# A recurrent layer followed by a mixture of experts: more buffers, another order and another loading engine in the last 20 tiles

### What is the reference?

```python
def cell(h, x):
    gi = x @ W_ih + b_ih
    gh = h @ W_hh + b_hh
    i_r, i_z, i_n = jnp.split(gi, 3, axis=-1)
    h_r, h_z, h_n = jnp.split(gh, 3, axis=-1)
    r = jax.nn.sigmoid(i_r + h_r)
    z = jax.nn.sigmoid(i_z + h_z)
    n = jnp.tanh(i_n + r * h_n)
    return (1.0 - z) * n + z * h
...
scores = jnp.einsum('btd,ed->bte', x, Wg)          # x: the hidden states
topk_s, topk_i = jax.lax.top_k(scores, 2)
probs = jax.nn.softmax(topk_s, axis=-1)
...
for e in range(E):                                  # E = 8, hidden width 352
    h = jax.nn.silu(jnp.einsum('btd,hd->bth', x, W1[e])) * jnp.einsum('btd,hd->bth', x, W2[e])
    y = y + w[..., e:e + 1] * jnp.einsum('bth,dh->btd', h, W3[e])
return x_in + y
```

### Which lines change?

In the tail the change
- gives gathered rows four buffers instead of three, transposed rows three instead of two, transposed hidden rows two instead of one, and the halved hidden rows two instead of one;
- places tile 50's down-projection behind B of tile 51; in the other tiles of the tail D of tile j-2 comes after B of tile j, where it stood ahead of B;
- moves the routing of group 30 one step earlier in the recurrence, and with it SyncE's loads for tiles 53 and 54 to step 255 and GpSimd's gather of tile 52 to step 254;
- has ScalarE load `mt` and `tsc` of tiles 55 to 70: those of tile j+2 after the sigmoid of tile j, where SyncE did it after issuing the transposition of tile j;
- lets `take_y` of tile j-2 follow `hidden_hi` of tile j on ScalarE, where it followed the sigmoid;
- makes the ring of scale tables 8 deep instead of 4, with semaphores to match.

```diff
@@ -130,14 +130,15 @@
         ranked = 4 if t < BS * EARLY else 3
-        if g >= 0 and s in (2, ranked):
-            work += [("R1" if s == 2 else "R2", g)]
+        soon = g == LAST - 1
+        if g >= 0 and s in (2 - soon, ranked - soon):
+            work += [("R1" if s == 2 - soon else "R2", g)]
         return work
+    LAST = GROUPS - 1
     main = [b for t in range(T) for b in blocks(t)]
-    LAST = GROUPS - 1
     tail = [("R1", LAST)]
@@ -146,10 +147,12 @@
             tail += [("R2", LAST)]
-        if j - 2 >= MAIN_TILES - 1:
-            tail += [("D0", j - 2), ("D1", j - 2)]
         if j < TILES:
             tail += [("B", j)]
+        if j == MAIN_TILES:
+            tail += [("D0", j - 1), ("D1", j - 1)]
+        elif j - 2 >= MAIN_TILES:
+            tail += [("D0", j - 2), ("D1", j - 2)]
     ROUTED_BEFORE_A, BATCH_BEFORE_B, B_BEFORE_BATCH = {}, {}, {}
@@ -263,15 +266,29 @@
         late = wih[:].rearrange("p a b n -> p (a b n)")
-        xg = (xgt[:, 0:2 * D],) + tuple(late[:, 2 * D * i:2 * D * (i + 1)] for i in range(3))
-        xT = tuple(v.rearrange("p (c t) -> p c t", t=P) for v in (xgt[:, 2 * D:4 * D], late[:, 6 * D:8 * D]))
-        ysc = (ysc_0,) + tuple(late[:, 2 * D * i:2 * D * (i + 1)].bitcast(F32) for i in (4, 5))
+
+        def late_slot(i):
+            return late[:, 2 * D * i:2 * D * (i + 1)]
+
+        xg = (xgt[:, 0:2 * D],) + tuple(late_slot(i) for i in range(4))
+        xT = tuple(v.rearrange("p (c t) -> p c t", t=P) for v in (xgt[:, 2 * D:4 * D],
+                                                                 *(late_slot(i) for i in range(4, 7))))
+        ysc = (ysc_0,) + tuple(late_slot(i).bitcast(F32) for i in (7, 8))
+        hidTs = (hidT,) + tuple(late_slot(i)[:, 0:2 * HB * P].rearrange("p (c t) -> p c t", t=P)
+                                for i in (9, 10))
+        hid16s = (hid16, late_slot(11)[:, 0:2 * HB * P].rearrange("p (i n) -> p i n", i=2))
         def x_slot(j):
-            return 0 if j <= MAIN_TILES else (j - MAIN_TILES) % 2
+            return 0 if j <= MAIN_TILES else 1 + (j - MAIN_TILES - 1) % 3
         def g_slot(j):
-            return 0 if j <= MAIN_TILES else 1 + (j - MAIN_TILES - 1) % 3
+            return 0 if j <= MAIN_TILES else 1 + (j - MAIN_TILES - 1) % 4
+
+        def t_slot(j):
+            return 0 if j < MAIN_TILES else 1 + (j - MAIN_TILES) % 2
+
+        def h_slot(j):
+            return 0 if j < MAIN_TILES else (j - MAIN_TILES) % 2
@@ -524,12 +542,12 @@
             def load_scales(j, v):
-                if j >= 4:
-                    sp.wait_ge(ffn_ops, ffn(j - 4, "DOWN_SCALE"))
+                if j >= RING:
+                    sp.wait_ge(ffn_ops, ffn(j - RING, "DOWN_SCALE"))
                 elif j == 0:
                     sp.wait_ge(etab_made, 2 * E)
-                sp.dma_start(tsc[:, j % 4], etab[:, bass.ds((v >> 5) & 7, 1), :].rearrange("p o n -> p (o n)")
-                             ).then_inc(tsc_loaded[j % 4], 16)
+                sp.dma_start(tsc[:, j % RING], etab[:, bass.ds((v >> 5) & 7, 1), :].rearrange("p o n -> p (o n)")
+                             ).then_inc(tsc_loaded[j % RING], 16)
@@ -539,16 +557,23 @@
                 sp.wait_ge(x_gathered[j % 4], 16 * (j // 4 + 1))
-                if j:
-                    sp.wait_ge(b_mm, j if j <= MAIN_TILES else j - 1)
-                sp.dma_start_transpose(xT[x_slot(j)], xg[g_slot(j)]).then_inc(gathered_turned[j % 2], 16)
+                if j and j <= MAIN_TILES:
+                    sp.wait_ge(b_mm, j)
+                elif j > MAIN_TILES + 3:
+                    sp.wait_ge(b_mm, j - 2)
+                sp.dma_start_transpose(xT[x_slot(j)], xg[g_slot(j)]).then_inc(gathered_turned[j % 4], 16)
...
                 sp.wait_ge(ffn_ops, ffn(j, "HID_LO"))
-                if j:
+                if j and j < MAIN_TILES:
                     sp.wait_ge(d_mm, j)
-                sp.dma_start_transpose(hidT, hid16[:].rearrange("p i n -> p (i n)")).then_inc(hid_turned, 16)
+                elif j >= MAIN_TILES + 2:
+                    sp.wait_ge(d_mm, j - 1)
+                elif j:
+                    sp.wait_ge(pads_made, 1)
+                sp.dma_start_transpose(hidTs[t_slot(j)], hid16s[h_slot(j)][:].rearrange("p i n -> p (i n)")
+                                       ).then_inc(hid_turned[j % 2], 16)
@@ -600,23 +625,25 @@
                             take_up(j + 1)
+                    elif j in (MAIN_TILES + 2, MAIN_TILES + 3) and t == T - 1:
+                        sp.wait_ge(gh_ready, behind_n(t))
+                        take_up(j)
                     elif t == base(j) - 2:
...
             turn_rows(LAST)
-            take_up(MAIN_TILES + 2)
-            for j in range(MAIN_TILES + 1, TILES):
+            turn_gathered(MAIN_TILES + 1)
+            turn_gathered(MAIN_TILES + 2)
+            store_rows(LAST)
+            turn_gathered(MAIN_TILES + 3)
+            for j in range(MAIN_TILES + 4, TILES):
+                if j - 4 >= MAIN_TILES:
+                    turn_hidden(j - 4)
                 turn_gathered(j)
-                if j - 2 >= MAIN_TILES:
-                    turn_hidden(j - 2)
-                if j + 2 < TILES:
-                    if stage(j + 2) == LAST and stage(j + 1) < LAST:
-                        store_rows(LAST)
-                    take_up(j + 2)
-            turn_hidden(TILES - 2)
-            turn_hidden(TILES - 1)
+            for j in range(TILES - 4, TILES):
+                turn_hidden(j)
@@ -632,12 +659,12 @@
                 pool.wait_ge(h_stored, 16 * there)
-                if j - 3 > MAIN_TILES:
-                    pool.wait_ge(gathered_turned[(j - 3) % 2], 16 * ((j - 3) // 2 + 1))
+                if j - 4 > MAIN_TILES:
+                    pool.wait_ge(gathered_turned[j % 4], 16 * (j // 4))
                 elif j > MAIN_TILES:
...
                 elif j:
-                    pool.wait_ge(gathered_turned[(j - 1) % 2], 16 * ((j - 1) // 2 + 1))
+                    pool.wait_ge(gathered_turned[(j - 1) % 4], 16 * ((j - 1) // 4 + 1))
                 else:
@@ -717,26 +744,25 @@
                 for j in range(TILES):
-                    if t == base(j) - 3:
+                    if t == base(j) - 3 or (j == MAIN_TILES + 1 and t == T - 2):
                         pool.wait_ge(gh_ready, behind_n(t))
...
                 g, s = divmod(t - GS, GS)
-                if g >= 0 and s == 5:
+                if g >= 0 and s == 5 - (g == LAST - 1):
                     pool.wait_ge(gh_ready, behind_n(t))
...
                     grow(g)
-                elif g >= 1 and s == 1:
+                elif 1 <= g and s == 1:
                     pool.wait_ge(gh_ready, behind_n(t))
-            gather(MAIN_TILES + 1)
+            gather(MAIN_TILES + 2)
             add_rows(MAIN_TILES - 2)
-            gather(MAIN_TILES + 2)
             gather(MAIN_TILES + 3)
@@ -851,7 +877,7 @@
                 act.wait_ge(a_mm, j + 1)
-                act.wait_ge(tsc_loaded[j % 4], 16 * (j // 4 + 1))
+                act.wait_ge(tsc_loaded[j % RING], 16 * (j // RING + 1))
                 if j:
@@ -863,9 +889,13 @@
                 act.wait_ge(ffn_ops, ffn(j, "UP_SCALE"))
-                if j:
-                    act.wait_ge(hid_turned, 16 * j)
-                S.activation(hid16[:, 0, 0:HE], hid[:], ACT.Copy, scale=hscale[:, 0:1]).then_inc(hid_hi, 1)
+                free = j - 1 if j <= MAIN_TILES else j - 2
+                if j == MAIN_TILES + 1:
+                    act.wait_ge(pads_made, 1)
+                elif free >= 0:
+                    act.wait_ge(hid_turned[free % 2], 16 * (free // 2 + 1))
+                S.activation(hid16s[h_slot(j)][:, 0, 0:HE], hid[:], ACT.Copy, scale=hscale[:, 0:1]
+                             ).then_inc(hid_hi, 1)
@@ -874,6 +904,16 @@
                              ).then_inc(y_taken, 1)
+
+            def take_up(j):
+                g = stage(j)
+                act.wait_ge(list_ready, g + 1)
+                v = act.value_load(tile_list[j:j + 1, g:g + 1], min_val=0, max_val=DUMMY)
+                act.wait_ge(meta_stored, 32 * GROUPS)
+                act.wait_ge(y_added, 16 * (j - RING + 1))
+                act.dma_start(mt[:, j % RING], meta[bass.ds(v * P, P), :]).then_inc(mt_loaded[j % RING], 16)
+                act.dma_start(tsc[:, j % RING], etab[:, bass.ds((v >> 5) & 7, 1), :].rearrange("p o n -> p (o n)")
+                              ).then_inc(tsc_loaded[j % RING], 16)
@@ -922,7 +962,7 @@
                             take_y(j - 1)
-                if t >= GS and t % GS == (4 if t < BS * EARLY else 3):
+                if t >= GS and t % GS == (4 if t < BS * EARLY else 3) - (t // GS == LAST):
                     probabilities(t // GS - 1)
@@ -934,12 +974,16 @@
                 gate_sigmoid(j)
-                if j > MAIN_TILES:
-                    take_y(j - 2)
-                else:
+                if j == MAIN_TILES:
                     probabilities(LAST)
```

(37 more changed lines are left out.)

### Where does the old version spend its time?

The page is one execution under the profiler, slowest core; times in us unless marked ns, Lnnn a source line. Parts: engine busy times, 40 slices in busy tenths (PEclk is TensorE's granted clock), DMA queues, the critical chain, the costliest instruction groups (busy, mean ns, idle before and its releaser), DMA issues.

```text
span 1482.2 us, 86083 instructions
## 1 busy us (share of the span) xinstructions
PE 1356.5 (92%) x36554; PEld 1162.0 (78%) x36554; DVE 1038.8 (70%) x4116; ACT 754.7 (51%) x2145; POOL 408.8 (28%) x850
## 2 busy tenths in 40 slices
PE   2887887799999999999999999999999999988885
PEld 1877787788888888888888888888888888864442
DVE  7787787867776777777777777777777777753332
ACT  6666675544544454454545545454555545433332
POOL 1001212123223232222333323233222323344333
PEclk9999888899999999999999999999999999989998
DMA  8455524234444355444445544444355445446873
GB/s 292 124 142 131 125 71 103 68 50 74 65 68 75 74 74 70 76 70 75 79 74 73 75 62 74 74 79 78 62 74 79 72 72 79 71 85 120 126 105 51
DMA packets 264567, 129.44 MB, mean 87 GB/s; under 512 B 206975, under 2 KB 239743, under 8 KB 264192
## 3 DMA queue, kind: packets, MB, share of 16 engines
q1 hardware_dynamic: 246240, 90.30, 34.3%
q0 software_dynamic: 17952, 33.64, 12.5%
HBM read 59.12 MB, written 35.72 MB: 64 GB/s over the span
## 4 chain that ended last, share of the span: by engine, by line
PE 74%; DVE 12%; DMA 6%; issue 4%; SPq 1%; ACT 1%; POOL 1%; DVEq 0%; POOLq 0%; ACTq 0%
PE gn_bank L1362 12%; PE gz_ps L1362 12%; PE b_ps L1384 8%; PE gi_ps L1384 8%; PE y_ps L1428 7%; PE a_ps L1415 7%; PE gr_ps L1353 6%; PE b_ps L1415 6%; PE gr_ps L1347 6%; DVE wexp L1031 2%; DMA out_y<-work,mt 1%; DMA out_y<-wih,mt 1%; DMA xgt<-wih 1%; DVE npre L1061 1%; DMA work<-hid 1%
## 5 line engine op out<-in xcount | busy, mean ns | idle before, releaser
L1362 PE MATMUL gz_ps<-hlog,whh 128*128 128x32 f16 x8192 | 247.5, 177 | 10.2 <-issue 10.2
L1362 PE MATMUL gn_bank<-hlog,whh 128*128 128x32 f16 x8192 | 246.7, 177 | 3.0 <-issue 2.9
L1362 PEld LDWEIGHTS gz_ps<-hlog,whh 128*128 128x128 f16 x8192 | 225.3, 96 | 11.9 <-issue 11.3
L1362 PEld LDWEIGHTS gn_bank<-hlog,whh 128*128 128x128 f16 x8192 | 225.0, 96 | 4.1 <-issue 3.8
L654 POOL DMA_INDIRECT out_y<-work,mt x57 | 93.4, 1639 | 477.0 <-PE gz_ps L1362 388.1
L839 ACT ACTIVATE rs<-rpre,sc 128x64 f32<-128x64 f32 x256 | 88.6, 346 | 190.5 <-DVE rpre L1048 190.1
L1347 PEld LDWEIGHTS gr_ps<-hlog,whh 128*128 128x128 f16 x4096 | 130.6, 96 | 57.6 <-DVE hlog L1076 33.5
L1428 PE MATMUL y_ps<-wexp,work 128*128 x639 | 161.4, 386 | 11.2 <-DMA work<-hid 10.5
L1347 PE MATMUL gr_ps<-hlog,whh 128*128 128x16 f16 x4096 | 141.1, 170 | 29.5 <-DVE hlog L1076 28.3
L1384 PE MATMUL b_ps<-xs,wih 128*128 128x64 f16 x4752 | 161.2, 196 | 2.9 <-issue 1.6
L1384 PEld LDWEIGHTS b_ps<-xs,wih 128*128 128x128 f16 x4752 | 152.3, 100 | 4.6 <-issue 3.2
(11 more groups left out here) (204 smaller groups left out, 2211.6 us busy)
## 6 DMA issues: line engine op xcount, KB each, us to landing
wexp<-in_w_units SPq DMA_DIRECT2D x46, 256.0 KB, 3.6
x_raw<-in_x_feat SPq DMA_DIRECT2D x32, 256.0 KB, 3.7
out_y<-in_x_tok SPq DMA_DIRECT2D x16, 512.0 KB
h_tok<-xrow SPq DMA_DIRECT2D x32, 256.0 KB, 3.6
wexp<-in_w_hh SPq DMA_DIRECT2D x4, 768.0 KB, 6.8
wexp<-in_w_inproj SPq DMA_DIRECT2D x4, 768.0 KB, 12.1
wexp<-in_w_units SPq DMA_DIRECT2D x15, 192.0 KB, 4.6
mt<-meta SPq DMA_DIRECT2D x71, 1.0 KB, 2.8
```

The source lines that it names most:

```text
L1362: mm = pe.matmul(dst[:, j], whh[:, i, k, m * P:(m + 1) * P], h[:, k], start=False, stop=True, skip_group_check=True)
```

### What were the times without the change?

| what | value |
|---|---|
| time, median of 3 runs | 1483.23 us (1480.68 to 1484.16) |
| the profiled execution: its time, its span | 1483.92 us, 1482.2 us |
| busy share of the span: TensorE matmul, VectorE, ScalarE, GpSimd | 92%, 70%, 51%, 28% |
| stretch 1256 to 1300 us (recurrence and tiles together): TensorE busy | 43.8 of 44.0 us |
| stretch 1340 to 1380 us (tail): TensorE busy, DMA share | 31.9 of 40.0 us, 0.77 |
| stretch 1380 to 1420 us (tail): TensorE busy, DMA share | 33.7 of 40.0 us, 0.79 |
| stretch 1460 to 1482.2 us: TensorE busy | 6.1 of 22 us |
| wait of the gathers of the tail for tile entries | 42.9 us in 13 waits |
| wait of down-projections for the hidden rows' transposition | 10.5 us in 8 waits |
| GpSimd's issues in the tail: gather of tile 53, then 54, then `append(LAST)` | at 1326.01, 1329.05 and 1330.36 us |
| GpSimd's last addition | issued at 1477.82 us |

### What happened to the run time?

The edit cost 2.2% of the run time.

The kernel became slower: 1513.8 us as the median of 10 runs (1508.76 to 1523.61) against 1482.4 us for the kernel before in the same comparison (10 runs). The ratio is 1.0221, with a 95% interval of 1.0193 to 1.0250.

The account below looks back on a forecast made before the run. It took a loop of 7.0 us a tile to bound the tail: gather 58 near 1359, twelve more to 1443 instead of 1446.5, then unchanged additions of 35.7 us; about 3 us less, 1480 us, range 1467 to 1489.

Parts of the forecast that it names:

- Step one: Tail, tiles 57 to 70: TensorE needs 6.1 us a tile while gathers come every 6.96 us, so not the bound.
- Step two: Tail: one hidden-row buffer sets the old pace, transposition 4.65 us then down-projection 2.13 us in turn; a second removes it.
- Step three: Tail: A, sigmoid, entries, gather and transposition from A to A make 14.0 us for two tiles, 7.0 us a tile.
- Step four: Start of the tail: last choices appended some 4 us sooner, gather 57 stays near 1356, gather 58 near 1359 instead of 1363.
- Step five: After the last gather: the same chained additions take 35.7 us to the end of the span.
- strongest case for a slower kernel: Tail: streams' transfers meet, loop takes 15 us instead of 14, kernel 1487 us; chance of slower by over 0.2%: 0.30.

### Why was the prediction wrong?

The prediction was 1480 us, a little faster, with a range of 1467 to 1489; measured were 1513.8 us against 1482.4. (A, B and D are the two up-projections and the down-projection of a tile; its entries are the row numbers and weights that GpSimd gathers by.)

**The main cause.** ScalarE asks for the entries of tile j+2 only behind A and the sigmoid of tile j. Before, SyncE asked for them once it had issued the transposition of the gathered rows of tile j, which A of tile j still has to wait for, and one of hidden rows. This ties the tail to a loop of two tiles that TensorE cannot run ahead of, and in the changed kernel the transposition of another tile's hidden rows and its D stand in that loop, too. With the loads alone given back to SyncE and everything else of the change kept, the kernel ran at 0.9954 of the kernel before (0.9918 to 0.9991) instead of 1.0221 (SyncE then asked right behind the transposition, one place sooner than in the kernel before); with the loads asked for one tile earlier, still by ScalarE, at 0.9996. Put into the kernel before as the only change, the late loads cost 1.1% (ratio 1.0114, 1.0084 to 1.0145), about half of the loss.

**Step one, TensorE is not the bound of the tail: right.** Between the gathers of tiles 57 and 70 it was busy for 77.5 of 90.5 us before and for 83.9 of 115.0 us after.

**Step two, the single buffer for transposed hidden rows set the old pace, and a second one removes that loop: the traces fit it, but no run tested the buffer by itself.** In the kernel before, SyncE issued the hidden rows' transposition within 0.1 us of the end of the D that freed the buffer in at least 10 of the 13 turns between these gathers, and the loads stood behind it. In the changed kernel with its loads given back to SyncE the 13 gathers took 83.3 us, against 90.5 us before. That gain is of all the other parts of the change together, the loads' sooner place on SyncE included.

**Step three, the new loop takes 14.0 us for two tiles, 7.0 us a tile: this is the step that failed.** The prediction's loop was A of tile j, its sigmoid, the entries of tile j+2, their gather, its transposition, A of tile j+2. It found the loop and left out half of what stands in it. SyncE issues the transposition of the hidden rows of tile j-1 behind that of the gathered rows of tile j+2, and TensorE does D of tile j-1 ahead of A of tile j+2. So the hidden transposition (3.2 us after an issue slot of 1.5 us) and D (3.7 us) stand between gather and A. A turn read from the trace takes 17.0 us, and a gather came every 8.85 us. With the hidden rows' transposition moved ahead alone, the ratio fell from 1.0221 to 1.0089. The links that were counted were sized too small as well: alone in the chain, in that variant, they took 16.5 us, not 14.0. A took 3.0 us on average where 1.96 was put in, as three of the five ran mostly at the lower of TensorE's two clock levels after a wait; entries took 3.3 us instead of 2.2 and the transposition 4.8 instead of 3.5. Sigmoid and list value took 1.1 us, less than the 1.9 put in. The medians of the kernel before did not hold in the changed schedule: with the hidden rows first, the medians in the tail were 3.0 us for the entries and 4.4 us for most of the transpositions.

**Step four, the start of the tail gains a little and gather 57 stays where it was: wrong.** The last group's choices were appended 10.8 us after the last step instead of 13.5, so 2.7 us sooner, not 4. But gather 57 came 45.1 us after the last step instead of 39.1. It waits for A of tile 55, and this A stood behind D of tile 52, whose hidden rows were transposed behind the gathered rows of tile 55. That is the missed order again, but only a part: with the hidden rows first gather 57 still came after 42.0 us, and in the kernel before with the late loads alone after 45.0. With the loads on SyncE it came after 35.4 us.

**Step five, the additions behind the last gather take 35.7 us: nearly right,** 37.2 us.

**The prediction's strongest case for a slower kernel** named the right loop with the right sign, but put it at 15 us for two tiles and the kernel at 1487 us; its price was off by the same missing links.

**What stays open.** In the traces of the kernel after and its four variants the last step of the recurrence comes at 1321 to 1325 us; in those of the kernel before and its one variant at 1316.9 and 1317.5. Some 4 to 8 us of the profiled loss thus lie ahead of the tail. From step 248 to 255, where the routing was moved, at most 1 us of it arises (33.2 us before, 34.2 after, 33.5 to 34.2 in the variants); the rest is spread over many steps, and its cause was not found. It is not the main cause: the changed kernel with SyncE's loads has its last step at 1323.05 and is faster than the kernel before. How much of the gain of that variant comes from the buffers and how much from the loads' sooner place was not measured apart, either.

### What carries over to other kernels?

When the issue of a load is moved to another engine, the question is what that engine must have finished first: a load issued behind a consumer of tile j for tile j+2 makes a loop, and its length over the distance is the pace of the kernel. To size the loop, follow every queue that works in order (SyncE's transpositions, TensorE's matmuls) from the load to that consumer, since an unrelated item ahead of the right one belongs to the loop. When buffers are added for a deeper pipeline, look at the earliest load as well: here one tile more of distance was worth 2.2%, and the same distance was enough when the load was asked for ahead of A.

### What did the runs show of the hardware?

A wait on TensorE cost more than its length. In the kernel after, D of nine matmuls took 3.66 us after 4.1 us of idle time, with a granted clock of 0.56, and 2.10 us in a busy stretch with 0.98 (1401.6 to 1411.0 us); after 5.5 us of idle time another took 4.02 us at 0.50, which is the lower level (1.2 instead of 2.4 GHz). In the variant with SyncE's transposition of hidden rows first, four As on the chain took 3.5 to 3.7 us at 0.50 to 0.54, after 2.2 to 3.4 us of idle time; two took 2.0 us at 1.00, after 1.5 and 2.3 us. From gather 57 to gather 70 the granted clock of the kernel after was 0.87, against 0.96 before. The Trainium skill, page "TensorE: Matmul & The Clock Gate", section "What's actually happening", says that throttled is the default state and activity releases it; the rows here agree. In a loop that waits for DMA the slow matmuls stand in the loop itself and lengthen it by some 1.6 us in each turn where they are slow (3.6 against 2.0 us for an A).

The entries, a load of 1 KB, had a median of 2.2 us to landing in the tail of the kernel before and of the kernel after alike, but in the loop of the variant with the hidden rows' transposition first they took 1.7 to 4.1 us, 3.3 on average over five turns.
